# A residual turned once in the first stage, and weight splitting on one engine

## The diff under test

The residual with tokens in the partitions is now made in the first stage. VectorE turns each sample of a group by one transpose of 128 partitions x 512 elements, which turns every 32 x 32 block in its place (turn). ScalarE's queue stores the result with four DMAs per group, one for each band of 32 partitions, to a scratch in DRAM, so that each block lands in its transposed place (store_turned), in pieces of 128 floats. In the second stage one DMA per sample loads it (load_resid), and the sixteen transposes are gone. GpSimd's subtractions are gone too: VectorE makes w_lo of all twelve chunks, in pairs or singly between the other work of a step. The first stage's ring of raw chunks has four places instead of six, the buffer of turned samples takes the other two. The loop over groups is written out, and a step exists in four versions (no change, the expert ends with this sample, it begins, both), chosen by one nested branch.

```diff
-DV = 5
-PL = CHUNKS - DV
+EARLY = 5
+REST = CHUNKS - EARLY
 RING = 6
+FIRST_RING = 4
...
+    nat_dram = nc.dram_tensor("nat_scratch", (B, NQ, QUAD, NQ, P), F32, kind="Internal").ap()
+        turned = place("turned", GS * D, offset=raw_at + 4 * FIRST_RING * CH)
...
             def load_x(g, n, stores):
                 sp.wait_ge(x1_stored[n], 16 * stores)
+                sp.wait_ge(turn_done, (g - XB + 1) * GS)
                 sp.dma_start(xg[n][:, :], x_t[g]).then_inc(x_loaded[n], 16)
...
-                    for c in range(DV, CHUNKS):
-                        pool.wait_ge(w_hi_ready, word // 16 * CHUNKS + (c + 1))
-                        nc.gpsimd.tensor_tensor(chunk(w_lo, c), raw_chunk(c), chunk(w_hi, c).bitcast(F32), ALU.subtract)\
-                          .then_inc(late_ready, 1)
...
+            def store_turned(g):
+                act.wait_ge(turn_done, (g + 1) * GS)
+                for i in range(NQ):
+                    act.dma_start(nat_dram[bass.ds(g * GS, GS), :, :, i].rearrange("s j b n -> b (s j) n"),
+                                  turned[i * QUAD:(i + 1) * QUAD, :].rearrange("b (s j n) -> b (s j) n", s=GS, j=NQ))\
+                       .then_inc(nat_stored, 16)
...
                 store_x1(g, n)
+                store_turned(g)
...
+            def load_resid(s, n):
+                sample = entry(act, T_SAMPLE, s, B - 1)
+                act.dma_start(resid[n][:, :], nat_dram[bass.ds(sample, 1)].rearrange("a j b i n -> (a j b) (i n)"))\
+                   .then_inc(resid_loaded[n], 16)
...
+            def work(s, n, run, new, ends, first=False, last=False):
+                rest(range(EARLY, UG))
+                early(range(0, 1))
                 silu(s, 0, not first)
+                early(range(1, 2))
+                rest(range(UG, UG + 2))
                 if first:
                     for m, stores in enumerate((3, 4, 2)):
                         act.wait_ge(x1_stored[m], 16 * stores)
                     load_x1(1, 1)
                 else:
                     hidden_high(s - 1, 1)
                 if not last:
                     x1_high(s + 1, 1 - n, used=not first)
+                early(range(2, EARLY))
+                silu(s, 1, True)
+                rest(range(UG + 2, UG + 3))
+                hidden_high(s, 0)
+                rest(range(UG + 3, CHUNKS))
...
-                    act.wait_ge(x1_turned, s * QUADS + QUADS)
                     act.wait_ge(x1_lo_ready, s + 1)
                     load_x1(s + 2, n)
-                if not first and not last:
+                if first:
+                    act.wait_ge(nat_stored, 16 * NQ * G)
+                    load_resid(0, 0)
+                    load_resid(1, 1)
+                elif not last:
                     store(s - 1, 1 - n)
+                    load_resid(s + 1, 1 - n)
...
+            def turn(g, n):
+                if g > 0:
+                    dve.wait_ge(nat_stored, 16 * NQ * g)
+                dve.wait_ge(x1_made, g * KD + KD)
+                for s in range(GS):
+                    sample = slice(s * D, (s + 1) * D)
+                    nc.vector.transpose(turned[:, sample].rearrange("p (j k a) -> p k j a", j=NQ, k=KD),
+                                        xg[n][:, sample].rearrange("p (k j b) -> p k j b", k=KD, j=NQ)).then_inc(turn_done, 1)
...
+                turn(g, n)
                 if weights is not None:
-                    for k in range(2):
-                        first_run_low(weights[0], weights[1] + k)
+                    for c in weights:
+                        weight_low(c, chunk(raw, c % FIRST_RING), 0, 0)
+                    for c in weights:
+                        free_raw(c, 0, 0)
...
-                dve.wait_ge(x1_turned, s * QUADS + QUADS)
-                nc.vector.tensor_tensor(resid[n][:, :], resid[n][:, :], bias[:, bass.ds((run % 2) * BIAS + 4 * N, N)], ALU.add)\
+                dve.wait_ge(resid_loaded[n], (s - n) * 8 + 16)
+                nc.vector.tensor_tensor(by_quad, by_quad, bias_down, ALU.add)\
                   .then_inc(resid_ready, 1)
...
-                turn_x1(s, n, range(0, 4))
                 add_bias(s, 0, pre, run, wait_bias=True)
-                turn_x1(s, n, range(4, 12))
+                rest(range(EARLY, EARLY + 2))
+                early(range(0, 2))
                 if start != 0:
                     hidden_low(s - 1, 1)
...
                 gated(s, 0)
                 if not last:
                     x1_low(s + 1, 1 - n)
-                            low_parts(run + 1, s + 1, range(0, 4))
+                rest(range(EARLY + 2, UG))
+                early(range(2, 3))
                 add_bias(s, 2, pre, run)
-                turn_x1(s, n, range(12, QUADS))
+                rest(range(UG, UG + 2))
+                early(range(3, 4))
                 if start != 0 and not last:
                     finish(s - 1, 1 - n)
                 hidden_low(s, 0)
+                rest(range(UG + 2, CHUNKS))
+                early(range(4, EARLY))
+                dve.wait_ge(h_ready, s * 2 + 1)
+                add_bias(s, 3, gate, run)
+                gated(s, 1)
+                residual(s, n, run)
```

More of the change, by code:

```diff
@@ L50 @@
 QUAD = 32
-QUADS = (P // QUAD) ** 2
+NQ = P // QUAD
 T_SAMPLE, T_WORD, T_EXPERT = 0, B, 2 * B
@@ L158, in program @@
         bias_loaded = sem("bias_loaded")
-        w_hi_ready, raw_free, late_free = sem("w_hi_ready"), sem("raw_free"), sem("late_free")
-        w_ready, late_ready, ug_used, down_used = sem("w_ready"), sem("late_ready"), sem("ug_used"), sem("down_used")
+        hi_early_ready, hi_rest_ready = sem("hi_early_ready"), sem("hi_rest_ready")
+        raw_early_free, raw_rest_free = sem("raw_early_free"), sem("raw_rest_free")
+        early_ready, rest_ready = sem("early_ready"), sem("rest_ready")
+        ug_used, down_used = sem("ug_used"), sem("down_used")
+        turn_done, nat_stored = sem("turn_done"), sem("nat_stored")
+        resid_loaded = [sem(f"resid_loaded{n}") for n in range(2)]
         x1_loaded = [sem(f"x1_loaded{n}") for n in range(2)]
@@ L212, in load_x, with wait_converted @@
                 sp.wait_ge(x1_stored[n], 16 * stores)
+                sp.wait_ge(turn_done, (g - XB + 1) * GS)
                 sp.dma_start(xg[n][:, :], x_t[g]).then_inc(x_loaded[n], 16)
+            def wait_converted(c, runs_done):
+                if c < EARLY:
+                    sp.wait_ge(raw_early_free, runs_done * EARLY + (c + 1))
+                else:
+                    sp.wait_ge(raw_rest_free, runs_done * REST + (c + 1 - EARLY))
             sp.wait_ge(table_ready, 1)
             first = entry(sp, T_EXPERT, 0, E - 1)
-            for c in range(RING):
+            for c in range(FIRST_RING):
                 load_chunk(first, c, c, chunk(raw, c))
@@ L222, in _ @@
             load_x(4, 1, 1)
[L223 to L228, removed]
+            for c in range(FIRST_RING, CHUNKS):
+                wait_converted(c - FIRST_RING, 0)
+                load_chunk(first, c, c % FIRST_RING, chunk(raw, c % FIRST_RING))
+                if c in (6, 8):
+                    g = 5 + (c - 6) // 2
                     load_x(g, g % XB, g // XB)
@@ L234, in _ @@
                 expert = entry(sp, T_EXPERT, 1, E - 1)
-                sp.wait_ge(raw_free, CHUNKS)
+                sp.wait_ge(raw_early_free, EARLY)
+                sp.wait_ge(raw_rest_free, REST)
                 sp.wait_ge(x1_loaded[1], 16)
@@ L248, in _ @@
                     for c in range(CHUNKS):
[L250 to L253, removed]
+                        wait_converted(c, r - 1)
                         load_chunk(expert, c, c, raw_chunk(c))
@@ L312, in next_x_high, with first_run_high @@
                 x_high(g, n, k)
[L314 to L318, removed]
+            def first_run_high(c):
+                act.wait_ge(raw_loaded[c % FIRST_RING], (c // FIRST_RING) * 16 + 16)
+                nc.scalar.activation(chunk(w_hi, c), chunk(raw, c % FIRST_RING), ACT.Copy)\
+                  .then_inc(hi_early_ready if c < EARLY else hi_rest_ready, 1)
             def low_high(g):
@@ L349, in _ @@
             group(0, 0, 16)
-            with act.Fori(0, (G - 2) // XB) as i:
-                for n in range(XB):
-                    group(i * XB + (n + 1), (n + 1) % XB, i * 16 + (32 if n == 2 else 16), weights=(i, 2 * n))
+            for g in range(1, G - 1):
+                group(g, g % XB, (g + 1) // XB * 16 + (16 if (g + 1) % XB else 0), weights=(2 * g - 2, 2 * g - 1))
             act.wait_ge(x1_stored[0], 16)
@@ L392, in store, with weights_high, rest, early @@
                 act.dma_start(out[bass.ds(sample, 1)].rearrange("a t d -> t (a d)"), result[n][:, :]).then_inc(stored[n], 16)
[L394 to L407, removed]
+            def weights_high(run_before, index, chunks):
+                for c in chunks:
+                    act.wait_ge(raw_loaded[c], run_before * 16 + (64 if c < FIRST_RING else 16))
+                    if c < UG:
```

(174 more changed lines are left out.)

22 lines of the change are left out of this document (5 added, 17 removed).

## The computation

```python
# layer 0: x [32,128,512], w = cond_8 [32,8]
out = einsum('btc,oc->bto', x, W_base) + b_base
h = einsum('btc,erc->bter', x, As)                      # r = 16
x1 = x + out + einsum('bter,eor,be->bto', h, Bs, w) * 2.0
# layer 1: one expert per sample
expert = argmax(cond_8, axis=-1)
up = einsum('bsd,bhd->bsh', x1, W_up[expert]) + b_up[expert]       # h = 1024
gate = einsum('bsd,bhd->bsh', x1, W_gate[expert]) + b_gate[expert]
hidden = silu(up) * gate
return x1 + einsum('bsh,bdh->bsd', hidden, W_down[expert]) + b_down[expert]
```

## Where the time went without the edit

| what | value |
| --- | --- |
| time, median of 3 (lowest to highest) | 769.32 us (767.29 to 769.41) |
| the profiled execution: span | 766.8 us |
| TensorE matmul busy | 719.1 us (94%) |
| VectorE busy | 600.0 us (78%) |
| ScalarE busy | 214.9 us (28%) |
| GpSimd busy | 129.4 us (17%) |
| DMA | 96.14 MB, mean 125 GB/s |
| the chain that ended last: TensorE, VectorE, issue | 66%, 20%, 10% |

### Its profile

The page is one execution under the profiler, slowest core; times in us unless marked ns, Lnnn a source line. Parts: engine busy times, 40 slices in busy tenths (PEclk is TensorE's granted clock), DMA queues, the critical chain, the costliest instruction groups (busy, mean ns, idle before and its releaser), DMA issues.

```text
span 766.8 us, 12034 instructions
## 1 busy us (share of the span) xinstructions
PE 719.1 (94%) x3154; PEld 583.3 (76%) x3154; DVE 600.0 (78%) x1055; ACT 214.9 (28%) x304; POOL 129.4 (17%) x59
## 2 busy tenths in 40 slices
PE   8999999999988999799998899998987979999897
PEld 7788888888866887688886688886765757788675
DVE  6866554777698879887769887678999989777894
ACT  4232222112233124311223312132352433113320
POOL 0000000000044003410004400004515245000450
PEclk9999999999998999899999899999898999999899
DMA  7386522490035404450004540004664656100000
GB/s 247 111 343 245 193 109 68 149 359 29 28 137 185 158 27 137 152 190 27 27 27 137 187 155 27 27 27 141 214 233 137 207 183 195 72 27 27 28 15 27
DMA packets 33089, 96.14 MB, mean 125 GB/s; under 512 B 3377, under 2 KB 6450, under 8 KB 31154
## 3 DMA queue, kind: packets, MB, share of 16 engines
q1 hardware_dynamic: 18816, 70.79, 26.4%
q10 hardware_dynamic: 14258, 25.19, 9.7%
HBM read 79.19 MB, written 16.78 MB: 125 GB/s over the span
## 4 chain that ended last, share of the span: by engine, by line
PE 66%; DVE 20%; issue 10%; DVEq 3%; DMA 1%; SPq 0%; ACT 0%
PE bank L748 21%; PE bank L750 21%; PE bank L749 21%; DVE w_lo L550 4%; DVE row L661 3%; PE bank L821 3%; DVE late L661 3%; DVE row L667 3%; DVE hid_split L550 2%; DVE early L634 1%; DVE row L634 1%; DVEq L188 1%; DMA l_raw<-l_w 1%; DVE late L667 0%; DVEq L634 0%
## 5 line engine op out<-in xcount | busy, mean ns | idle before, releaser
L748 PE MATMUL bank<-w_hi,x_split 128*128 128x512 f32 x512 | 211.8, 414 | 18.9 <-DVE w_lo L550 18.9
L750 PE MATMUL bank<-w_hi,x_split 128*128 128x512 f32 x512 | 205.2, 401 | 0.0
L749 PE MATMUL bank<-w_lo,x_split 128*128 128x512 f32 x512 | 205.1, 401 | 0.0
L386 ACT ACTIVATE early<-early 128x512 f32<-128x512 f32 x64 | 40.4, 632 | 397.4 <-DVE early L634 397.4
L748 PEld LDWEIGHTS bank<-w_hi,x_split 128*128 128x128 f32 x512 | 99.5, 194 | 40.7 <-DVE w_lo L550 18.6
L277 POOL TENSOR_TENSOR w_lo<-raw_late,w_hi 128x1024 fp32r<-128x1024 f32 x42 | 111.9, 2686 | 75.2 <-ACT w_hi L405 75.2
L748 PE MATMUL bank<-w_hi,hid_split 128*128 128x512 f32 x256 | 104.6, 409 | 18.0 <-DVE hid_split L550 18.0
L750 PEld LDWEIGHTS bank<-w_hi,x_split 128*128 128x128 f32 x512 | 99.3, 194 | 22.4
L749 PEld LDWEIGHTS bank<-w_lo,x_split 128*128 128x128 f32 x512 | 99.5, 194 | 19.1
L277 POOL TENSOR_TENSOR w_lo<-raw,w_hi 128x1024 fp32r<-128x1024 f32 x7 | 16.9, 2410 | 537.1 <-ACT w_hi L405 537.1
L750 PE MATMUL bank<-w_hi,hid_split 128*128 128x512 f32 x256 | 103.7, 405 | 0.0
(11 more groups left out here) (94 smaller groups left out, 753.8 us busy)
## 6 DMA issues: line engine op xcount, KB each, us to landing
raw<-l_w SPq DMA_DIRECT2D x54, 512.0 KB, 4.9
raw_late<-l_w SPq DMA_DIRECT2D x42, 512.0 KB, 4.1
bias<-l_b SPq DMA_DIRECT2D x8, 1280.0 KB, 7.0
out<-late ACTq DMA_DIRECT2D x32, 256.0 KB, 2.4
xg<-x_t SPq DMA_DIRECT2D x7, 1024.0 KB, 4.9
x_scratch<-xg ACTq DMA_DIRECT2D x7, 1024.0 KB, 4.8
x<-x_scratch ACTq DMA_DIRECT2D x16, 256.0 KB, 2.8
early<-x_scratch ACTq DMA_DIRECT2D x16, 256.0 KB, 2.8
```

The costliest lines, as they stand in the source:

```text
L386: nc.scalar.activation(act_up[:, :], pre[:, :], ACT.Silu).then_inc(silu_ready, 1)
L748: nc.tensor.matmul(dst, still_hi, moving_hi, start=first, stop=False)
L749: nc.tensor.matmul(dst, still_hi, moving_lo, start=False, stop=False)
L750: return nc.tensor.matmul(dst, still_lo, moving_hi, start=False, stop=last)
```

## Timing with the edit

Change in run time: +0.42%.

| | before | after |
| --- | --- | --- |
| time, median of 8 | 768.6 us | 771.69 us |
| ratio (95% interval) | | 1.0042 (1.0025 to 1.006) |
| profiled execution: span | 766.8 us | 772.2 us |
| TensorE matmul busy | 719.1 us | 715.8 us |
| VectorE busy | 600.0 us | 430.1 us |

A forecast was written before the change was run, and what follows sets the result against it. The prediction took TensorE to bound the kernel, losing time at expert changes while waiting for VectorE. Its sum was 769.3 - 52 (won at the changes) + 5 (lost at the seam), about 722 us, between 704 and 744 us.

The forecast's parts named there:

- One change of expert costs about 9 us, the seven about 64 us; 52 us of it can be won: TensorE's idle time and slow clock after it at expert changes; about 1.5 us of each was expected to stay.
- VectorE is late because GpSimd subtracts at the same time: At expert changes, a w_lo chunk takes VectorE 1.651 us beside GpSimd's subtractions, 1.221 us where GpSimd is idle.
- its sum of VectorE's work: Two steps around a change: 14.6 us of chunks for 8.3 us now, 9.7 us of transposes removed, 3.4 us less.
- the sharing: VectorE and GpSimd working at the same time at expert changes, claimed to make VectorE late for TensorE.
- The wide transposes cost at most 1.2 us each and fit into idle time: First stage: four wide transposes a group, at most 1.2 us each, fit into VectorE's idle time.
- 5 us lost at the seam: Between the two stages, the second sample's load stands behind 1 MB of turned stores; estimated loss 5 us.
- the sum: The whole kernel's forecast: 769.3 us, less 52 won at expert changes, plus 5 lost at the seam, about 722 us.
- The way to a slower kernel that the prediction named: First stage: small stores fall behind loads, VectorE and TensorE wait 9 us in each of seven groups; about 780 us, slower 0.07.

## Afterwards

### Why the prediction was wrong

Predicted were 722 us, 704 to 744; measured 771.69 us, 0.4% above before. **The main cause is code loading on VectorE.** The change writes VectorE's step out in four versions behind one branch, so that the loop over the steps (two per turn of the loop) is much longer. VectorE's jump back to the loop's start took 0.2 to 0.3 us in the kernel before, and takes 2.7 to 5.7 us now; the jump over three versions to the one that applies adds 1.9 us in the case read closely. In both, VectorE stands still while a packet of instructions moves on the DMA engines. Right after a change of expert TensorE needs a semaphore at the head of the next step, and waited for it six times, 22.0 us in all; behind each of these waits its granted clock fell to 0.5, and in the case read closely the matmuls came 0.43 us apart instead of 0.23.

With one version of VectorE's step, and the same arithmetic and transfers, the kernel took 719.25 us: 52.4 us of what was measured, with the jump back at 0.2 to 0.3 us. A block of 140 instructions that are never run, put behind each step, added 70.5 us to that kernel (with the first stores later): 719.68 to 790.22 us, with the jump back at 3.5 to 6.1 us. Packets on the instruction queue between 200 and 700 us: none before, 65 after, 5 with one version, 75 with the block. With the next expert's weights loading, the jump back took 5.3 to 5.7 us (six times), otherwise 2.7 to 3.4 us (seven times). In one of the six read closely, the packet moved more than 3 us after the jump, and until then the weights' queue kept all 16 engines busy. So the fetch seems to stand behind the weights; that is read within one trace, and no run took the weights away.

The Trainium skill, "Runtime: NRT & Kernel Launch", section "Instruction fetch mechanics", has it that a taken branch whose target isn't in the current window forces a DMA fetch before execution goes on. The trace agrees, with 1.9 us without work at the jump over three versions and 4.9 us at the jump back beside the weights.

Point by point:

- *One change of expert costs about 9 us, the seven about 64 us; 52 us of it can be won.* Right that this could be won, and too low. With one version of the step TensorE was busy from 190 to 290 us without a gap, at full clock. That kernel's third sample starts 24.3 us later than before (184.09 against 159.82 us), its profiled span is 47.6 us shorter (719.2 against 766.8 us): so it won 72 us in the rest of the second stage.
- *VectorE is late because GpSimd subtracts at the same time.* This was the wrong reason. With GpSimd's subtractions put back, one version of VectorE's step and no transposes in it, operations of VectorE were stretched from 0.68 to 2.9 us as before, and the kernel took 715.73 us. With all of w_lo on VectorE, GpSimd idle, and the sixteen transposes back in each step, it took 758.66 us; without the transposes 719.25 us. So the transposes in the step, 4.85 us of VectorE's time in a step of 17.3 us (two splits of x1 follow each other at 177.12 and 194.40 us in the kernel before), are what has to go; with them gone VectorE has room for a GpSimd that holds it up. The prediction had the transposes in its sum of VectorE's work, and named the sharing as the cause. That the sharing costs nothing by itself is not shown for a kernel that keeps the transposes: where they were put back, VectorE also had seven more chunks to make at each change.
- *The wide transposes cost at most 1.2 us each and fit into idle time.* Right as to the size, 0.678 us, and VectorE had the time. But in the first group the turn came only behind the table of the samples' order, which put its stores behind the first expert's loads.
- *5 us lost at the seam.* Mis-sized: the first stage and the seam cost 23.6 us. Of this 14.8 us had gathered before the first sample of the second stage, where the sum had nothing, and the rest at the seam, where VectorE waited 7.12 us for the first residual to return from DRAM. The way to a slower kernel that the prediction named, small stores behind large loads, came true in one group out of eight: ScalarE needed 9.24 us for the first group's four issues, and TensorE did 74 matmuls from 30 to 60 us where it did 134 before. Issued one group later the stall came back there, and the kernel took 719.68 us. With part of the first expert's loads held behind these stores the issues took 5.42 us and the kernel 716.19 us, against 9.62 us and 719.25 us without the hold. So the loads explain part of it; the rest stays open.
- *The step that failed:* the sum held arithmetic and transfers only, and put the code itself at nothing. That a step in four versions makes VectorE's loop much longer, with jumps in each step, was part of the change and got no term. It cost 52.4 us, as much as the whole gain that was forecast. Without it the kernel took 719.25 us, close to the 722 us, but that is luck: two errors against each other, 20 us more won in the second stage than forecast and 19 us more lost before it and at the seam.

### What to carry to other kernels

Versions of a loop body behind a branch are not free because only one is run. They make the loop longer, and here every jump back to its start then cost the engine 2.7 to 5.7 us instead of 0.2 to 0.3, and the jump over the versions another 1.9 us in the case read closely. Keep the common path in one piece and put short branches around what differs, or count the jumps as operations with a duration. Look for it in the profile as idle time that nothing released ("issue"), with packets on the instruction queue beside it. And where two things slow an engine, a row with a stretched operation shows that it is slowed, not that this sets the time: ask whether the engine would still be late with the other one gone.

### What I had not expected of the hardware

- A block that is never run cost 70.5 us in a kernel of 720 us, with a gap of 9.44 us on VectorE after a change of expert. Of this the loop's jump back to its start took 6.06 us.
- The kernel before, with a loop of the same two steps, moved nothing on the instruction queue from 200 to 700 us.
- ScalarE's queue can be held by its own issue: four issues of 256 KB in pieces of 512 B took 9.24 us with the loads of the first expert under way, and 5.42 us with part of them held back. The second group's four, with none of SyncE's loads moving, took 3.34 us.
- TensorE waited 3.60 us up to 272.87 us, and 0.89 us up to 276.22 us. From 273.4 to 280.2 us its granted clock was 0.50, the lower of its two levels (1.2 and 2.4 GHz), and the matmuls came 0.43 us apart instead of 0.23 us:

```profile
276.99 0.43 PE bank L813
...
280.63 0.23 PE bank L813
```
